# Attention: three score banks by turns, one transposing bank filled in halves, queries projected two chunks ahead

### What is the reference?

```python
# layer 0, stage s2: queries from x, keys and values from the context
qh, kh, vh = heads(x @ wq + bq), heads(ctx @ wk + bk), heads(ctx @ wv + bv)   # 16 heads of 8
weights = softmax(einsum('bhqd,bhkd->bhqk', qh, kh) / sqrt(8), axis=-1)
y = merge(einsum('bhqk,bhkd->bhqd', weights, vh)) @ wo + bo
x = layernorm(x + y)
# layer 1, stage s5: the same, with scores = where(mask == 0, -1e9, scores)
```

### What does the change do?

The scores get three banks. Even pairs use banks 0 and 1, odd pairs banks 1 and 2; the outer bank is filled first and waits only for the shift of the pair before last, and the middle bank, filled second, waits for the shift of the pair before. The transposed weights have one bank in place of two: four blocks go in, ScalarE copies them out, and the other four go into the same bank once that first copy is done. TensorE's order becomes: first half of the transposes, first half of the scores, second half of the transposes, second half of the scores. From chunk 2 on, queries are projected and copied in pair 3, two chunks ahead, in place of pair 0, one chunk ahead.

```diff
-        s_ps = ps("s_ps", (P, 2, W))
-        t_ps = ps("t_ps", (P, 2, W))
+        s_ps = ps("s_ps", (P, 3, W))
+        t_ps = ps("t_ps")
...
+        OUTER = (0, 1)
+
+        def pair_banks(pair):
+            return s_ps[:, pair % 2:pair % 2 + 2].rearrange("p a (h s) -> p (a h) s", s=S)
...
-            def scores(u, pr, n):
+            def batch_scores(u, pr, n, b):
+                at, bank = 2 * pr + b, s_ps[:, pr % 2 + b]
+                for q, k in ((0, 1), (1, 0), (1, 1)):
+                    mm = pe.matmul(bank, Qbd[u][:, q, at], Kbd[:, u, k, at], start=(q == 0), stop=(q == k == 1 and not masked))
...
+            def scores_first(u, pr, n):
+                pair = n * PAIRS + pr
...
-                if inside(n, -1) or pr:
-                    pe.wait_ge(e_ready, n * PAIRS + pr)
-                for b in range(2):
...
-                mm.then_inc(s_ready, 1)
+                if pair > 1:
+                    pe.wait_ge(e_ready, pair - 1)
+                batch_scores(u, pr, n, OUTER[pr % 2])
+
+            def scores_second(u, pr, n):
+                pair = n * PAIRS + pr
+                if pair:
+                    pe.wait_ge(e_ready, pair)
+                batch_scores(u, pr, n, 1 - OUTER[pr % 2]).then_inc(s_ready, 1)
+
+            def transposes(pr, n, half):
+                pair = n * PAIRS + pr
+                if half == 0:
+                    if chunk_count == 1:
+                        keep_warm(pe, g, z1[:], 5)
+                    pe.wait_ge(exp_ready, pair + 1)
+                if pair or half:
+                    pe.wait_ge(pt_copied, 2 * pair + half)
+                for c in range(4):
+                    mm = pe.transpose(t_ps[:, c * P:(c + 1) * P], E[:, pr % 2, half * 8 + 2 * c:half * 8 + 2 * c + 2, :], ident[:])
+                mm.then_inc(pt_ready, 1)
...
             # TensorE, side work
-                    if inside(n, 1):
+                    if n == 0 and inside(n, 1):
                         pe.wait_ge(k_copied, n + 2)
                         keys.project_q(pe, g, z1[:], n + 1)
...
+                if pr == 3 and inside(n, 2):
+                    pe.wait_ge(k_copied, n + 3)
+                    keys.project_q(pe, g, z1[:], n + 2)
...
             def body(n, u):
                 for pr in range(PAIRS):
-                    transposes(pr, n)
-                    if pr < PAIRS - 2:
-                        scores(u, pr + 2, n)
-                    elif inside(n, 1):
-                        scores(1 - u, pr + 2 - PAIRS, n + 1)
+                    ahead = (u, pr + 2, n) if pr < PAIRS - 2 else (1 - u, pr + 2 - PAIRS, n + 1)
+                    transposes(pr, n, 0)
+                    if inside(ahead[2], 0):
+                        scores_first(*ahead)
+                    transposes(pr, n, 1)
+                    if inside(ahead[2], 0):
+                        scores_second(*ahead)
                     beside(pr, n, u)
...
             # ScalarE, side work
+                if pr == 3 and inside(n, 2):
+                    copy_q(n + 2, u)
                 if pr == 3 and norm.has(n - 1):
                     norm.square(act, n - 1)
...
-                        act.copy(PT[:, half * 4:half * 4 + 4], t_ps[:, half].rearrange("p (c q) -> p c q", q=P)).then_inc(pt_copied, 1)
+                        act.copy(PT[:, half * 4:half * 4 + 4], t_ps[:].rearrange("p (c q) -> p c q", q=P)).then_inc(pt_copied, 1)
...
             # VectorE: shift reads pair_banks(pair); low_q moves to pair 3, n + 2, in the same way
```

More of the change, by code:

```diff
@@ L775, in attention_stage @@
         y_halves = (z0[:, 0:HW], ot_ps[:, 0:HW])
-        norm = Norm(nc, sb, sem, g, y_ready, y_halves, (s_ps[:, 1, 0:HW], t_ps[:, 0, 0:HW]), ps=z0[:],
+        norm = Norm(nc, sb, sem, g, y_ready, y_halves, (s_ps[:, 1, 0:HW], t_ps[:, 0:HW]), ps=z0[:],
                     unscaled=chunk_of(g, chunk_count - 1) if early_q else None)
@@ L836, in _ @@
         def _(pe):
-            def scores(u, pr, n):
+            def batch_scores(u, pr, n, b):
+                at, bank = 2 * pr + b, s_ps[:, pr % 2 + b]
+                for q, k in ((0, 1), (1, 0), (1, 1)):
+                    mm = pe.matmul(bank, Qbd[u][:, q, at], Kbd[:, u, k, at], start=(q == 0), stop=(q == k == 1 and not masked))
+                if masked:
+                    mm = pe.matmul(bank, keys.pick[:], keys.drop[:], start=False, stop=True)
+                return mm
+            def scores_first(u, pr, n):
+                pair = n * PAIRS + pr
                 if pr == 0:
@@ L947, in _ @@
             keep_warm(pe, g, o_ps[:], 12 if early_q else 14)
-            scores(0, 0, 0)
+            scores_first(0, 0, 0)
+            scores_second(0, 0, 0)
             keep_warm(pe, g, o_ps[:], 2)
-            scores(0, 1, 0)
+            scores_first(0, 1, 0)
+            scores_second(0, 1, 0)
             chunks(body)
@@ L1045, in shift @@
                 pair, e = n * PAIRS + pr, pr % 2
-                s = s_ps[:].rearrange("p a (h s) -> p (a h) s", s=S)
+                s = pair_banks(pair)
                 dve.wait_ge(s_ready, pair + 1)
@@ L1068, in body @@
                     scale(pr, n)
-                    if pr == 0 and inside(n, 1):
+                    if pr == 0 and n == 0 and inside(n, 1):
                         keys.low_q(dve, Qbd[1 - u], z1, n + 1)
@@ L1076, in body @@
                         keys.low_k(dve, z1[:], n + 2, u)
+                    if pr == 3 and inside(n, 2):
+                        keys.low_q(dve, Qbd[u], z1, n + 2)
             if not keys.spread_early:
```

### What did one profiled run look like?

One profiled execution on the slowest core, in us unless ns is written; L12 is line 12 of the kernel. 1 busy time (PEld: TensorE's weight loads), 2 busy tenths in 40 slices (PEclk: granted clock), 3 DMA queues, 4 the chain that ended last, 5 costly groups with the idle time before them and its releaser, 6 DMA issues. The chain is left out here.

```text
span 640.4 us, 11188 instructions; the slowest of 8 cores (632.5 to 640.4 us)
## 1 busy us (share of the span) xinstructions
PE 582.6 (91%) x4508; PEld 407.7 (64%) x4508; DVE 396.0 (62%) x710; ACT 332.3 (52%) x563; POOL 195.7 (31%) x165
## 2 busy tenths in 40 slices
PE   5899999977999999989899999798899997988997
PEld 3677777745767666767656564465468873555774
DVE  2655455688577677777157874899957723424454
ACT  3376777835577666775355616300024514555755
POOL 1435778560001000000015524122362103441653
PEclk9899999999899999999899999999989999889999
DMA  8900000002212211120000005000000000200000
GB/s 230 317 5 2 1 1 0 1 10 50 32 31 41 50 29 36 38 34 1 1 2 1 1 2 192 6 1 0 1 3 2 3 3 4 83 1 0 1 1 17
DMA packets 23091, 19.74 MB, mean 31 GB/s; under 512 B 18368, under 2 KB 20160, under 8 KB 22144
## 3 DMA queue, kind: packets, MB, share of 16 engines
q1 hardware_dynamic: 23040, 19.03, 11.5%
HBM read 15.09 MB, written 0.26 MB: 24 GB/s over the span
## 5 line engine op out<-in xcount | busy, mean ns | idle before, releaser
L982 ACT ACTIVATE s_E<-s_E 128x1024 f32<-128x1024 f32 x36 | 38.1, 1059 | 70.5 <-DVE s_E L1051 70.5
L849 PE MATMUL s_s_ps<-s_Kbd,s_Qbd 128*128 128x512 f32 x216 | 61.9, 424 | 9.5 <-DVE s_E L1051 9.5
L1049 DVE TENSOR_REDUCE s_top<-s_s_ps 128x16 f32<-128x1024 f32 x36 | 44.1, 1224 | 36.9 <-PE s_s_ps L849 25.0
L1291 POOL TENSOR_TENSOR s_h<-s_u,s_a 128x512 f32<-128x512 f32 x16 | 20.2, 1283 | 143.7 <-ACT s_u L1260 143.7
L849 PEld LDWEIGHTS s_s_ps<-s_Kbd,s_Qbd 128*128 128x128 f32 x216 | 39.6, 197 | 20.3 <-issue 8.4
L876 PEld LDWEIGHTS s_o_ps<-s_Vbd,s_PT 128*64 128x64 f32 x1152 | 36.7, 138 | 17.6 <-ACT s_PT L1012 13.3
L1051 DVE TENSOR_TENSOR s_E<-s_s_ps,s_top 128x1024 f32<-128x1024 f32 x36 | 44.1, 1224 | 1.2
L876 PE MATMUL s_o_ps<-s_Vbd,s_PT 128*64 128x18 f32 x1152 | 40.3, 213 | 3.8 <-ACT s_PT L1012 3.8
L1012 ACT COPY s_PT<-s_t_ps 128x512 f32<-128x512 f32 x72 | 38.4, 584 | 8.1 <-PE s_t_ps L863 7.9
L863 PE MATMUL s_t_ps<-ident,s_E 128*128 128x128 f32 x288 | 40.8, 287 | 0.0
L2364 ACT ACTIVATE s_share<-s_E 128x128 f32<-128x128 f32 (+7 forms) x8 | 5.5, 693 | 66.3 <-DVE s_E L2492 66.3
(11 more groups left out here) (485 smaller groups left out, 1469.3 us busy)
## 6 DMA issues: line engine op xcount, KB each, us to landing
s_Kbd<-s_K SPq DMA_DIRECT2D x112, 32.0 KB
s_C<-in_ctxT SPq DMA_DIRECT2D x9, 256.0 KB, 2.9
others<-in_xT SPq DMA_DIRECT2D x1, 1792.0 KB, 12.7
s_raw_experts<-in_s_gate SPq DMA_DIRECT2D x1, 1280.0 KB, 9.4
s_raw_experts<-in_s_up SPq DMA_DIRECT2D x1, 1280.0 KB, 12.0
s_raw_experts<-in_s_down SPq DMA_DIRECT2D x1, 1280.0 KB, 6.5
s_w_down<-in_s_down SPq DMA_DIRECT2D x1, 1024.0 KB, 9.9
s_raw_experts<-in_s_gate SPq DMA_DIRECT2D x1, 1024.0 KB, 11.1
```

The source lines that it names most:

```text
L849: mm = pe.matmul(s_ps[:, b], Qbd[u][:, q, at], Kbd[:, u, k, at], start=(q == 0), stop=(q == k == 1 and not masked))
L982: act.activation(E[:, pr % 2], E[:, pr % 2], ACT.Exp, scale=DH ** -0.5).then_inc(exp_ready, 1)
L1049: dve.tensor_reduce(top[:, e], s, AX_X, ALU.max).then_inc(top_ready, 1)
```

### What were the times without the change?

| what | value |
|---|---|
| time, median of 3 runs | 641.37 us (640.11 to 644.7) |
| span of the profiled execution, slowest core (6) | 640.4 us |
| TensorE busy | 582.6 us, 91% |
| VectorE busy | 396.0 us, 62% |
| ScalarE busy | 332.3 us, 52% |
| GpSimd busy | 195.7 us, 31% |
| stage s2, first transposes to end of last pairs | about 142.9 to 299.9 us |

### What happened to the run time?

The edit cost 12.4% of the run time.

The changed kernel takes 722.16 us (median of 4 runs) against 642.79 us before (also 4 runs): a ratio of 1.124, 95% interval 1.1204 to 1.1276, so 79 us slower. One run here, 733.5 us, and one of the first experiment, 688.9 us, showed one die at a lower clock than the other and are left out of the ratios. The profiled execution has a span of 721.2 us on its slowest core, 80.8 us more than the profiled one of before.

The account below looks back on a forecast made before the run. A loop of waits through TensorE, VectorE and ScalarE, once a pair, was to bound stage s2: 6.9 us more a chunk over 7.5 chunks, about 51 us, plus 3 for stage s5 and 1 to 2 for clock: 696 us (682 to 712).

Parts of the forecast that it names:

- the right ring: Stage s2: second transposes wait for a copy behind the next pair's exponential, shift and scores; once a pair, 5.4 us.
- the clock: A less busy TensorE may be granted a lower clock here and there: 1 to 2 us.
- the length of a chunk: Stage s2: four rounds of 5.4 us plus 6.2 us make 27.8 us in place of 20.9, 6.9 more.
- That the third score bank could bring little: Stage s2: it removes the short wait of the scores for the shift, at most 1.5 us a chunk.
- That moving the queries only moves work within the ring: ScalarE's copy of the queries, moved to pair 3, stays on the same loop of waits; no gain or loss.
- side work: ScalarE's other work between exponential and copy: 14.5 us busy less four exponentials and eight copies, about 6.2 us a chunk.
- The tails: Stage s5 has two hops between pairs, some 3 us more; no extra term for the end of stage s2.
- The way to the other side: ScalarE reaches the first copy early, half bank costs nothing, eight chunks give back about 1.5 us each: 630 us; faster 0.03.

Follow-up runs that it names:

- the first experiment: The changed kernel with ScalarE taking the exponential of pair p+1 behind the two copies of pair p: 636.3 us, ratio 0.9909 to the kernel before.

### Why was the prediction wrong: the right ring, priced too short, and the clock all but left out?

The forecast was 696 us (682 to 712), slower; measured were 722 us. Of the 26 us between them about 12 are the clock, 8 the length of a chunk and 5 the ends of the two stages. Each of the three alone would have left the time inside the range.

**The cause, as forecast.** The main cause of the 79 us is a ring (a loop of waits walked once per pair) that the half bank closes together with ScalarE's order; at full clock it is worth 59 us, and a lower clock in its waits some 13 more. The second transposes of a pair wait for ScalarE's first copy, that copy stands behind the exponential of the next pair, the exponential waits for that pair's shift (VectorE's maximum and subtraction), the shift for its scores, and those scores stand, in TensorE's order, behind the previous second transposes. TensorE waited 56.2 us for the copy in stage s2. With only the exponential moved behind the copies the wait fell to 4.3 us and the kernel took 636.3 us, 86 us less.

**That the third score bank could bring little: right.** With it undone and the rest of the change kept, the kernel took 726.0 us, 4 us more. On the slowest cores some 3 of the 4 us lie in stage s5, where the maximum of the last pair came 22.2 us after that of the first with the bank and 25.4 us without it; over all cores it was 18.8 to 22.2 and 20.1 to 25.4 us. What the bank is worth with the ring open was not measured. The Trainium skill, "Perfetto Trace Analysis", section "Optimizing Tensor Performance", advises independent groups of products to rotate through different PSUM banks, so that the emptying of one overlaps the filling of the next. For the transposes, which lost the rotation, the traces agree only in part: TensorE waited 56.2 us for the copies with ScalarE's exponential ahead of them, but 4.3 us with the same single bank and the exponential behind them.

**That moving the queries only moves work within the ring: right.** The forecast was that the projection of the queries costs the same in either place. With it put back the kernel took 720.5 us beside 722.2.

**The length of a chunk: the term that was too small.** The forecast had 4 rounds of 5.4 us and 6.2 us of side work, 27.8 us. At full clock the rounds of a chunk measure 7.56, 7.31, 7.86 and 6.07 us, 28.8 in all; this is with two score banks and TensorE's waits filled with idle products, where the clock stayed at 1.00. A full-clock round of the changed kernel without its side work is 5.5 us: scores to the maximum 0.98, maximum and subtraction with handovers 2.52, exponential 0.96, copy and handover 0.62, transposes 0.42. The side work is 28.8 - 4 x 5.5 = 6.8 us. It had been sized as ScalarE's busy time less the full durations of copies and exponentials; but its instructions overlap by about 0.1 us in the timeline (an exponential that starts at 308.10 and lasts 1.06 us is followed at 309.06), so too much was taken off: with each exponential and each pair of copies counted 0.1 us shorter, the same 14.5 us leave 6.9. (The forecast's own figures give 6.1, not 6.2, and 7.5 times 6.9 is 52, not 51.) Over 7.5 chunks, 28.8 in place of 20.9 makes 59 us where 51 were forecast.

**The clock: the step that failed.** The forecast gave it 1 to 2 us, as a less busy TensorE in some places; it cost about 13. TensorE now waits 25 times in stage s2 for the copy, 2.2 us on average and up to 3.2 us, and its granted clock from 160 to 290 us fell from 0.99 to 0.81. That is a mixture of its two levels, 2.4 and 1.2 GHz: from 304 to 312 us it reads 1.00, from 316.3 to 321.5 us 0.50. Most of the ring is VectorE's and ScalarE's, but one half of the scores and one half of the transposes lie on it, and at the low clock they went from 0.98 to 1.67 us and from 0.42 to 0.76 us: about 1 us in each round that met the low clock. From the maximum of pair 1 to that of pair 31 of stage s2 the changed kernel took 72.0 us more than before (228.9 against 156.9), 13 more than the 59 of the ring at full clock. Filling the wait shows it from the other side: with two score banks, 11 idle products ahead of each long wait took the clock from 0.81 to 1.00, the same stretch from 228.3 to 216.4 us, and the kernel from 726.0 to 714.0 us. The Trainium skill, "TensorE: Matmul & The Clock Gate", Part 1, says that the throttled state is the default and activity releases it; by that rule, these traces agree (0.81 with the waits open, 1.00 with them filled).

**The tails.** Forecast were 3 us for stage s5; it took 4.8 more. The last pairs of stage s2 added 3.5 us that the sum did not have. Together: 59 + 13 + 3.5 + 4.8 = 80.3 of the 80.8 us by which the profiled spans differ; the 13 are what 59 leaves of 72.0.

**The way to the other side.** The forecast named 630 us if ScalarE reached the copy early enough for the half bank to cost nothing. With the exponential behind the copies it did, and the kernel took 636.3 us. But the kernel before, with ScalarE in that same order, took 631.1 us: even then the change is worth nothing, and is some 5 us on the wrong side. The two intervals, as ratios to the kernel before, just miss each other (0.9885 to 0.9934 and 0.9792 to 0.9884), so the 5 us are no more than likely. Three score banks with two full transposing banks need nine banks with the others as they are, and were not tried.

### What carries over to other kernels?

Before a buffer is halved and filled twice, write down what the engine that empties it has in front of the emptying in its own order, and follow that back: if it leads to the producer's previous round, the loop runs once per round, side work included, however idle each engine looks. Here the loop was opened by moving one instruction: the emptying went ahead of the work that waits for the producer. And a ring is priced twice: once by its length at full clock, from start to start in the timeline and not from busy times, and once more for what TensorE's clock loses in the new waits.

### What did the hardware show that was not expected?

Waits of 2.2 us on average and 3.2 us at most, with TensorE still shown busy 76% of the time (98.45 of 130 us), came with a granted clock of 0.81 from 160 to 290 us. 264 products whose result nobody reads, put into those waits, brought it back to 1.00 and made a kernel that does more work 12 us faster (726.0 to 714.0 us).
